# Weighted sums of two key chunks issued together at every second step, in a fused two-layer attention kernel

### Which function is being tuned?

```python
q = q.reshape(B, N, KV, GROUPS, hd) ...            # grouped heads
scores = jnp.einsum('bghnd,bhsd->bghns', q, k)
attn = jax.nn.softmax(scores / SCALE, axis=-1)
out = jnp.einsum('bghns,bhsd->bghnd', attn, v)
out = out.transpose(0, 3, 1, 2, 4).reshape(B, N, NUM_HEADS * HEAD_DIM)
return out @ Wo + bo
```

### What does the change do?

The weighted sums of two steps are issued in a row at every second step, behind that step's scores and second maxima block, in place of one at each step. A third buffer holds probabilities meanwhile. To make room for it the low query rows lie 34 entries apart for each head and no longer 64, and `shift_rows` transposes each head by itself: two transposes of 64 columns in place of one of 128. ScalarE's and GpSimd's instructions that write the low rows use the new spacing through the view `qlow`.

```diff
+QROW = H * ROWS2 + HALF - ROWS2
...
-S_RING, M_RING, PROBS_RING, MAX_RING, Q2_RING = 2, 3, 2, 4, 4
+S_RING, M_RING, PROBS_RING, MAX_RING, Q2_RING = 2, 3, 3, 4, 4
...
-        qlow = sb("qlow", [P, TILES, H, HALF], BF16)
+        qrows = sb("qrows", [P, TILES, QROW], BF16)
+        qlow = qrows[:, :, 0:H * ROWS2].rearrange("p t (h s) -> p t h s", s=ROWS2)
...
-        probs = [am[j][:].rearrange("p (h q) -> p h q", h=G) for j in range(PROBS_RING)]
+        probs2 = sb("probs2", [P, G * QB])
+        probs = [t[:].rearrange("p (h q) -> p h q", h=G) for t in (am[0], am[1], probs2)]
...
-                        last = t.transpose(dst[:, r * P:(r + 1) * P],
-                                           qlow[:, qt * RB + r, 2 * jj:2 * jj + 2, :].rearrange("p h s -> p (h s)"), ident_b[:])
+                        for side in range(2):
+                            first = (2 * jj + side) * ROWS2
+                            last = t.transpose(dst[side * HALF:(side + 1) * HALF, r * P:(r + 1) * P],
+                                               qrows[:, qt * RB + r, first:first + HALF], ident_b[:])
...
-                    if step >= 1:
+                    if step >= 2 and step % 2 == 0:
+                        weighted(step - 2)
                         weighted(step - 1)
...
+                weighted(STEPS - 2)
                 weighted(STEPS - 1)
```

More of the change, by code:

```diff
@@ L391, in _ @@
             for i in range(2):
-                g.memset(qlow[:, i * TILES // 2:(i + 1) * TILES // 2, :, :], 0.0).then_inc(s["filled"], 1)
+                g.memset(qrows[:, i * TILES // 2:(i + 1) * TILES // 2, :], 0.0).then_inc(s["filled"], 1)
             g.iota(expert_no[:], pattern=[[1, E]], base=0, channel_multiplier=0,
```

### Where does the old version spend its time?

The page is one execution under the profiler, slowest core; times in us unless marked ns, Lnnn a source line. Parts: engine busy times, 40 slices in busy tenths (PEclk is TensorE's granted clock), DMA queues, the critical chain, the costliest instruction groups (busy, mean ns, idle before and its releaser), DMA issues.

```text
span 4129.5 us, 76887 instructions
## 1 busy us (share of the span) xinstructions
PE 3939.3 (95%) x30982; PEld 1580.9 (38%) x30982; DVE 3458.9 (84%) x6806; ACT 2714.4 (66%) x3650; POOL 645.1 (16%) x1309
## 2 busy tenths in 40 slices
PE   6999999999899999999989999999998999999999
PEld 4654222222565422222256632222226653222222
DVE  4888999996588899999658889999956888999994
ACT  3445777778444577777844467777784446777777
POOL 4442000000344100000034410000003441000000
PEclk9999999999999999999999999999999999999999
DMA  1000000000000000000000000000000000000000
GB/s 50 14 14 19 1 11 1 11 6 1 14 15 13 18 1 11 1 12 6 1 16 14 14 16 1 11 9 4 6 1 16 14 13 15 1 11 11 1 6 6
DMA packets 43409, 42.48 MB, mean 10 GB/s; under 512 B 8112, under 2 KB 42800, under 8 KB 43056
## 3 DMA queue, kind: packets, MB, share of 16 engines
q1 hardware_dynamic: 43056, 37.57, 2.9%
HBM read 20.78 MB, written 16.78 MB: 9 GB/s over the span
## 4 chain that ended last, share of the span: by engine, by line
PE 85%; DVE 8%; ACT 3%; POOL 2%; issue 2%; POOLq 0%; DVEq 0%; ACTq 0%
PE bank L1345 24%; PE bank L1246 15%; PE bank L1332 10%; PE bank L1335 10%; PE bank L1076 3%; PE bank L1181 3%; PE bank L1190 2%; ACT am L708 2%; DVE mx L917 2%; PE bank L1174 2%; DVE osb L838 2%; PE bank L1066 2%; PE bank L1112 2%; PE bank L1123 2%; PE bank L1127 2%
## 5 line engine op out<-in xcount | busy, mean ns | idle before, releaser
L917 DVE TENSOR_REDUCE mx<-bank 128x1 f32<-128x512 f32 (+2 forms) x4096 | 2550.0, 683 | 106.1 <-PE bank L1246 99.5
L708 ACT ACTIVATE am<-bank 128x1024 f32<-128x1024 f32 x2048 | 1984.8, 1021 | 590.6 <-PE bank L1335 586.1
L1345 PE MATMUL bank<-am,v 128*32 128x512 f32 x8192 | 1091.0, 605 | 2.6 <-ACT am L708 2.6
L1246 PE MATMUL bank<-k,q 64*128 64x512 bf16 (+2 forms) x4224 | 789.6, 380 | 40.0 <-DVE mx L917 22.8
L1332 PE MATMUL bank<-q,k 64*128 64x512 bf16 x4096 | 780.2, 378 | 6.3 <-ACT am L708 1.7
L1335 PE MATMUL bank<-q,k 34*128 34x512 bf16 x4096 | 779.0, 377 | 0.0
L1246 PEld LDWEIGHTS bank<-k,q 64*128 64x128 bf16 x4224 | 197.0, 93 | 1153.0 <-DVE mx L917 1065.4
L516 POOL TENSOR_TENSOR qlow<-mmax,minus_one 128x8 bf16<-128x8 f32 x128 | 29.4, 230 | 2441.0 <-DVE mmax L925 2441.0
L1332 PEld LDWEIGHTS bank<-q,k 64*128 64x128 bf16 x4096 | 201.7, 95 | 253.9 <-ACT am L708 110.1
L1335 PEld LDWEIGHTS bank<-q,k 34*128 34x128 bf16 x4096 | 200.2, 94 | 199.7
L1345 PEld LDWEIGHTS bank<-am,v 128*32 128x32 f32 x8192 | 161.2, 108 | 265.6 <-issue 258.9
(11 more groups left out here) (166 smaller groups left out, 3914.4 us busy)
## 6 DMA issues: line engine op xcount, KB each, us to landing
xin<-in_L_attn_x_dram SPq DMA_DIRECT2D x64, 128.0 KB, 2.0
xres_dram<-xn2T SPq DMA_DIRECT2D x64, 128.0 KB, 1.7
yt<-xres_dram SPq DMA_DIRECT2D x16, 512.0 KB, 3.8
out_dram<-yt SPq DMA_DIRECT2D x16, 512.0 KB, 2.9
wqkv<-in_L_attn_W_qkv_dram SPq DMA_DIRECT2D x1, 768.0 KB, 5.6
wu<-in_L_ffn_Wu_dram SPq DMA_DIRECT2D x2, 256.0 KB, 4.4
wve<-in_L_ffn_Wv_dram SPq DMA_DIRECT2D x2, 256.0 KB, 4.7
woe<-in_L_ffn_Wo_dram SPq DMA_DIRECT2D x1, 512.0 KB, 5.0
```

Source lines behind the costliest of these rows:

```text
L708: a.activation(probs[step % PROBS_RING][:, 2 * pair:2 * pair + 2, :], score_banks(entry), ACT.Exp, scale=HD ** -0.5).then_inc(s["s_read"], 1)
L917: v.reduce_max(mx[pu % MAX_RING][:, side, r:r + rows, column:column + 1] if rows == 1 else mx[pu % MAX_RING][:, side, r:r + rows, column], ...
L1246: last = mm(banks_of_sides[side][:, i * wide:(i + 1) * wide], q1[half, jj, at:at + P], k1[half, jj // 2, key:key + wide], start=True, stop ...
L1345: last = mm(banks[HB * h:HB * (h + 1), O_BANK, :], v1[:, kc, grp % KV, :], probs[step % PROBS_RING][:, h, :], start=kc == 0, stop=kc == KC ...
```

### How long did it take before?

| what | value |
|---|---|
| median of 3 runs | 4133.04 us (4124.84 to 4133.52) |
| profiled execution | 4131.19 us, span 4129.5 us |
| TensorE matmuls | busy 3939.3 us (95%), 30982 |
| VectorE | busy 3458.9 us (84%) |
| ScalarE | busy 2714.4 us (66%) |
| GpSimd | busy 645.1 us (16%) |
| granted TensorE clock, mean | 0.992 |

### What happened to the run time?

Change in run time: +9.4%.

The changed kernel takes 4520.02 us (4519.0 to 4521.21) against 4132.8 us before (4124.84 to 4133.52): ratio 1.0942, 95% interval 1.0923 to 1.0961, so 387 us slower. The mean granted TensorE clock is 0.992, as before.

The account below looks back on a forecast made before the run. The prediction took TensorE and VectorE as both full, with the spacing of maxima blocks over three banks deciding. It summed 4133 + 356 + 15 to about 4500 us and predicted 4495 us, range 4390 to 4570.

Parts of the forecast that it names:

- VectorE and TensorE are both full, so any gap costs: Where the sums move: VectorE's row maxima busy 182.9 of 200 us, waiting only 6.1 us; a step lasts 2.49 us.
- The walk through one pair: Two attention steps from a dry VectorE: 5.80 to 5.85 us instead of 4.98, about 0.84 more; 106 pairs a batch, 356 us.
- Pairs with one block less, and the last steps without blocks, break even: Pairs with a one-block step (12 of 237 filled steps a batch) and unfilled last steps: roughly no change.
- The split transposes cost 15 us: Transposes of low query rows: 512 more matmuls, at most 0.1 us each on the path, partly hidden, estimated 15 us.
- The saved turn between kinds of matmul gives 0.1 us a pair back: After the two adjacent sums on TensorE: one switch between kinds of matmul fewer, some 0.1 us less a pair.
- The two terms of the forecast: What was added to the time before: 356 us for pairs paying in full, 15 us for the split transposes.

### Why the prediction of a 9% slowdown held

**The main cause.** Three single banks take the blocks whose row maxima VectorE reads, and a block fills two of them, so VectorE never has more than three banks in hand, about 1.9 us of work at 0.62 us each. In the kernel before, blocks started 1.17 and 1.32 us apart, one with the scores between, one with a weighted sum. With both sums of a pair of steps in one place, blocks start 1.21, 1.16, 1.20 and then 2.17 us apart. In that last gap VectorE runs out of work, for about 0.86 us a pair, and in the kernel before it was the engine without slack (182.9 us of 200 busy in maxima). The gap on the other side of the pair, where the sum was taken away, gives nothing back: there the third block is ready early and waits 0.8 us for a bank to be read. So a pair with four blocks takes 5.74 us in place of 4.98. The 105 such pairs of each batch grew by 320 us in all four batches, and the 21 pairs with three or no blocks by the other 67 us of the 387.

What shows it: with one sum at each step and the rest of the change kept, the kernel took 4135.7 us against 4130.7. With a block put between the two sums, so that they were no longer adjacent but the long gap stayed (2.19 us), it took 4578.9 us and VectorE still ran dry 0.88 us a pair. With half of ScalarE's exponentials left out, pairs with four blocks stayed at 5.73 us. With half of each row maximum left out they fell to 5.53 us.

**The forecast, step by step.**

- *VectorE and TensorE are both full, so any gap costs.* Right for VectorE. TensorE was less tight than read: with half of each maximum left out, the kernel before took 4044.9 us at 2.41 us a step, not 2.49. The wait stood in the row of a weight load, whose idle time VectorE ended, and not in the matmul rows.
- *The walk through one pair: third block at 2.41 us, fourth at 3.66, next pair at 5.80 to 5.85.* Measured 2.37, 3.57 and 5.74. The mechanism and the order of waits were right, the size was not: 0.84 us a pair against 0.76. VectorE read faster than the walk had it: its first maximum was done 1.11 us after the block and not 1.16, and the next ones followed every 0.60 us, not 0.624, which is a mean that has small waits in it. And the walk's own terms, 3.66 + 0.32 + 2.00 - 0.1, make 5.88 us; it said 5.80 to 5.85, a slip that brought it nearer to what was measured. It counted 106 pairs a batch in full, and 105 lie between a batch's first sums and its last. So this term was forecast at 356 us and is 320 us.
- *Pairs with one block less, and the last steps without blocks, break even.* This step failed. Pairs with three blocks went from 4.68 to 5.53 us (38 us in all) and pairs with none from 4.24 to 5.10 us (29 us in all). For most of them the reason is a second ring that the forecast had not walked: scores have two buffers, ScalarE empties each in 0.97 us, and it stands idle while the two sums run (1.33 us in a pair without blocks). Afterwards TensorE waits 0.74 and 0.31 us for it. With half of each exponential left out, the pairs with none and seven of the twelve with three blocks were back at about their length before the change (medians 4.24 and 4.68 us); the other five, with two blocks in the odd step, stayed at 5.41 us and fell to 5.31 with half of each maximum left out, so the maxima banks set them.
- *The split transposes cost 15 us.* With one sum at each step again, the layout, the third buffer and the transposes together cost 5 us.
- *The saved turn between kinds of matmul gives 0.1 us a pair back.* It gives 0.14 us: the two sums together take 1.86 us up to the next block (610.55 to 612.41 us in the changed kernel's profile), where two apart take 1.00 us each. The Trainium skill, TensorEngine Tiling (Array Packing), section Key Properties, says that a change of tiling mode drains TensorE; that agrees with a sum that takes 1.00 us up to the next block but 0.88 us up to another sum.

The two terms of the forecast were 356 and 15 us. The pairs with four blocks, with nearly all that the transposes cost in them, grew by 320 us, 51 us less; the pairs that were said to break even grew by 67 us. The two errors nearly cancel, which is why 4495 us came so close to 4520. That closeness is luck: the total is better than its parts.

**Two bounds, one behind the other.** Where each row maximum took only half of its columns, in the kernel before and in the changed one, the change still cost 352 us (4397.0 against 4044.9), at 5.53 us a pair, and TensorE then waited for ScalarE. Where each exponential took half of its columns as well, the kernel took 4243.4 us at 5.26 us a pair. So for a pair with four blocks TensorE's own work is at most 4.74 us (5.26 less the 0.52 us that it still waited for VectorE there), the score buffers allow 5.53 and the maxima banks 5.74. Relieving one of them would not have rescued the change: halving the maxima bought back 123 us of the 387 (4520.0 to 4397.0), halving the exponentials alone 56 us (4464.1). Each of these kernels ran once, those with half exponentials on another chip, where the kernel before took 4135.9 us. The Trainium skill, Perfetto Trace Analysis, section Optimization Strategy, says that the same gap repeating on an engine that should be saturated can mean that there is too little room for the next tile. The trace has such a gap: about 0.86 us of VectorE's time, once in every pair with four blocks. That more banks would close it no run shows; all eight are in use, four for scores, three for maxima, one for the sums. With the same three banks and a sum at each step there is no such gap.

### What carries over to other kernels?

When work is regrouped on one engine, look at what the others live on meanwhile: list the start times of the producer's blocks and compare the longest gap with what the ring ahead of each consumer holds (here 2.17 us against banks for 1.9 us, of which less is left once the block is made). An extra buffer for the product that is delayed (probabilities) does nothing for the rings that are starved (scores, maxima). Walk every ring through one period, the second tightest too, and the stretches where the first is inactive: here the second set the pairs with no blocks and most of those with three.

### What did the runs show that was not expected?

- A matmul's row can hide a wait that the row of its weight load shows. In the kernel before, the second block started 0.29 us after the last score matmul and its row carried no wait; with half of each maximum left out it was 0.22 us. The row of its weight load had 0.41 us of idle time, ended by VectorE; with half maxima that mark was gone.
- Two sums in a row were not what cost. With a block between them a pair took 5.87 us, more than the 5.74 us with the sums adjacent, since the block after the long gap then came 1.32 us later and not 1.21, and VectorE waited once more.
- Halving the width of a row maximum from 512 to 256 columns (two of them in 0.76 us, where a full one alone is 0.68 us) shortened the wait of the third block only from 0.8 to 0.52 us. From the start of a block to its first maximum 0.42 us pass at either width.
- Twice as many transposes of half the width took no longer: eight of 64 columns lasted 0.41 us up to the end of the last, as four of 128 had lasted 0.40 us.
